# Overlapping quantisation with the down projection, and moving the B/C broadcasts of a Mamba scan

**Trace summary.** One profiled execution on the slowest core, in us unless ns is written; L12 is line 12 of the kernel. 1 busy time (PEld: TensorE's weight loads), 2 busy tenths in 40 slices (PEclk: granted clock), 3 DMA queues, 4 the chain that ended last, 5 costly groups with the idle time before them and its releaser, 6 DMA issues.

```text
span 5555.2 us, 45893 instructions; the slowest of 8 cores (5523.7 to 5555.2 us)
## 1 busy us (share of the span) xinstructions
PE 1640.4 (30%) x7227; PEld 850.8 (15%) x7308; DVE 3922.8 (71%) x10735; ACT 1865.0 (34%) x4106; POOL 207.6 (4%) x380
## 2 busy tenths in 40 slices
PE   0013410321131041032114104101002677775555
PEld 0002200110020020011002002000000223332222
DVE  1332788888888888888888888888886556542221
ACT  0234534343443433344324333432221222232222
POOL 0451000000000000000000000000000000000000
PEclk9998655655575575566557557555555788887777
DMA  7313202310320240041003003001001333214444
GB/s 230 109 60 83 61 0 77 93 32 0 118 84 0 80 122 0 20 141 49 0 6 105 0 0 90 21 0 46 0 0 51 121 107 102 92 33 151 151 152 136
DMA packets 316920, 378.37 MB, mean 68 GB/s; under 512 B 19346, under 2 KB 257042, under 8 KB 314516
## 3 DMA queue, kind: packets, MB, share of 16 engines
q1 hardware_dynamic: 298324, 329.26, 19.1%
q0 software_dynamic: 18304, 46.16, 2.2%
HBM read 329.22 MB, written 46.14 MB: 68 GB/s over the span
## 4 chain that ended last, share of the span: by engine, by line
DVE 40%; issue 16%; PE 16%; DMA 13%; ACT 11%; DVEq 1%; POOL 1%; SPq 0%; ACTq 0%; POOLq 0%
DVE hbuf L609 16%; DVE dbub L602 7%; DVE ypb L623 5%; ACT dAb L593 5%; DVE yA L626 3%; DMA wdqt<-s_wdq 3%; PE psBC L572 3%; PE psBC L579 2%; DMA s_wdq<-wdstg 2%; PE psC L1027 2%; PE psB L1027 2%; PE psI L445 1%; DMA wo_buf<-s_woutT 1%; DMA wch<-s_winT 1%; DMA wqf<-wuT 1%
## 5 line engine op out<-in xcount | busy, mean ns | idle before, releaser
L609 DVE TENSOR_TENSOR_SCAN hbuf<-dAb,dbub 128x256 bf16<-128x256 bf16 x2048 | 1402.3, 685 | 181.4 <-ACT dAb L593 181.3
L626 DVE TENSOR_TENSOR yA<-yA,ypb 128x256 f32<-128x256 f32 x1920 | 816.3, 425 | 204.3 <-DVE ypb L623 6.4
L593 ACT ACTIVATE dAb<-delta_t,alneg 128x256 bf16<-128x256 bf16 x2048 | 905.9, 501 | 12.9 <-DVE hbuf L609 12.6
L572 PE MATMUL psBC<-shstB,ones 1*128 1x256 f32 x256 | 147.8, 677 | 2474.3 <-DVE shstB L569 2474.3
L583 ACT ACTIVATE Bsb<-psBC 128x256 bf16<-128x256 f32 x128 | 49.0, 383 | 1878.4 <-PE psBC L579 1370.6
L602 DVE TENSOR_TENSOR dbub<-du_t,Bsb 128x256 bf16<-128x256 bf16 x2048 | 584.1, 286 | 23.1 <-ACT Bsb L583 19.4
L623 DVE TENSOR_TENSOR ypb<-hbuf,Csb 128x256 bf16<-128x256 bf16 x1920 | 514.3, 268 | 0.0
L572 PEld LDWEIGHTS psBC<-shstB,ones 1*128 1x128 f32 x256 | 61.8, 298 | 2524.8 <-issue 2524.8
L445 PE MATMUL psI<-xnsc,wch 128*128 128x256 bf16 x2048 | 307.2, 316 | 146.7 <-DMA wch<-s_winT 129.6
L1045 DVE TENSOR_TENSOR outsb<-dnsb,smt 128x1024 f32<-128x1024 f32 x16 | 19.6, 1222 | 369.2 <-ACT dnsb L1037 369.2
L445 PEld LDWEIGHTS psI<-xnsc,wch 128*128 128x128 bf16 x2048 | 221.8, 113 | 236.8 <-issue 185.1
(11 more groups left out here) (148 smaller groups left out, 3197.9 us busy)
## 6 DMA issues: line engine op xcount, KB each, us to landing
wch<-s_winT SPq DMA_DIRECT2D x128, 512.0 KB, 4.2
wdqt<-s_wdq SPq DMA_DIRECT2D x64, 1024.0 KB, 5.8
wo_buf<-s_woutT SPq DMA_DIRECT2D x64, 512.0 KB, 4.6
wcf<-w_inT SPq DMA_DIRECT2D x8, 2048.0 KB, 14.5
wab<-wgT SPq DMA_DIRECT2D x32, 512.0 KB, 4.3
wab<-wuT SPq DMA_DIRECT2D x32, 512.0 KB, 4.3
wab<-wdT SPq DMA_DIRECT2D x32, 512.0 KB, 4.2
wqf<-wgT SPq DMA_DIRECT2D x64, 256.0 KB, 3.4
```

The costliest lines, as they stand in the source:

```text
L572: P.op("tensor", lambda t, bk=bk: t.matmul(psBC[bk][:, 0:CH], ones2[64:65, 0:128], shstB[64:65, :], start=True, stop=True), reads=["shB", ...
L593: P.op("scalar", lambda s, q=q, n=n, b=b: s.activation(dAb[b][:], delta_t[p][:, q * CH:(q + 1) * CH], AF.Exp, bias=0.0, scale=alneg[:, q * ...
L609: P.op("vector", lambda v, b=b, b3=b3: v.tensor_tensor_scan(hbuf[b3][:], dAb[b][:], dbub[b3][:], 0.0, ALU.mult, ALU.add), reads=["dA:%d" % ...
L626: P.op("vector", lambda v, q=q, b=b: v.tensor_add(yA[:, q * CH:(q + 1) * CH], yA[:, q * CH:(q + 1) * CH], ypb[b][:]), reads=["yA:%d" % q, ...
```

**Starting point.**

| | before |
|---|---|
| median of 3 runs | 5561.44 us |
| profiled execution | 5556.87 us |
| its span, slowest core | 5555.2 us |
| spans of the 8 cores | 5523.7 to 5555.2 us |
| busy DVE / ACT / PE | 3922.8 / 1865.0 / 1640.4 us |
| scan stage, 450 to 4300 us: DVE busy | 3287.67 us of 3850 |
| last stage, 4985 to 5555 us: DMA busy, moved | 0.45, 148 GB/s |
| last stage: granted TensorE clock | 0.75 |

**Computes.**

```
xn = layernorm(x)
# Mamba block: d_inner 2048, n_state 16, chunks of 256 tokens
xc, res = split(xn @ W_in.T + b_in)
u = silu(causal_conv3(xc) + conv_b)
dlt, Bm, Cm = split(u @ W_x.T, [64, 80])
delta = softplus(dlt @ W_dt.T + b_dt)
dA = exp(delta * A);  dBu = delta * Bm * u          # for each of 16 states
carry = dA * carry + dBu;  y = sum_n(carry * Cm)    # carry is 0 at the start of each chunk
attn = (y * silu(res)) @ W_out.T + b_out
# feed-forward, inner width 4096: activations to 8 bits by row, weights to -1, 0, 1
ffn = bitlinear(silu(bitlinear(xn, w_gate)) * bitlinear(xn, w_up), w_down)
out = x + attn + ffn
```

**Change tried.** In `post_scan` the broadcast is numbered over all chunks (`gg`), is recorded at block 2 of the state before instead of block 8, and the first broadcast of the next chunk is recorded at body 226 of the current one instead of at its own start; `Bsb` and `Csb` get three buffers instead of two. In the last stage the body of a group becomes two generators: `f2_a` (quantise and transpose) and `f2_b` (load, multiply, evict, add, store). `f2_a` of group g+1 is recorded between the steps of `f2_b` of group g, 2 steps for every 3, with a second pair of `guqT` tiles. To make room `tmg` becomes the same tile as `tqg`, and `outsb` the same as `dnsb`.

```diff
--- before.py
+++ after.py
@@ -404,8 +404,8 @@
     dbub = [salloc(mstk, "dbub%d" % i, [128, CH], BF16) for i in range(3)]
     hbuf = [salloc(mstk, "hbuf%d" % i, [128, CH], BF16) for i in range(3)]
     ypb = [salloc(mstk, "ypb%d" % i, [128, CH], BF16) for i in range(4)]
-    Bsb = [salloc(mstk, "Bsb%d" % i, [128, CH], BF16) for i in range(2)]
-    Csb = [salloc(mstk, "Csb%d" % i, [128, CH], BF16) for i in range(2)]
+    Bsb = [salloc(mstk, "Bsb%d" % i, [128, CH], BF16) for i in range(3)]
+    Csb = [salloc(mstk, "Csb%d" % i, [128, CH], BF16) for i in range(3)]
     cva = [salloc(mstk, "cva%d" % i, [128, CH], F32) for i in range(2)]
     cvb = [salloc(mstk, "cvb%d" % i, [128, CH], F32) for i in range(2)]
     cvc = cva
@@ -560,22 +560,25 @@
 
     def post_scan(sc):
         p = sc % 2
+        g0 = sc * 16
         bodies = [(n, q) for n in range(16) for q in range(16)]
         L = len(bodies)
 
-        def emit_bc(n):
-            bk = n % 2
-            e2 = n % 2
-            P.op("vector", lambda v, n=n, p=p: v.stream_shuffle(
-                shstB[64:96, :], BCt[p][64:96, :], [n] * 32),
-                reads=["BCt:%d" % p], writes=["shB"])
+        def emit_bc(gg):
+            n = gg % 16
+            pp = (gg // 16) % 2
+            bk = gg % 2
+            e2 = gg % 3
+            P.op("vector", lambda v, n=n, pp=pp: v.stream_shuffle(
+                shstB[64:96, :], BCt[pp][64:96, :], [n] * 32),
+                reads=["BCt:%d" % pp], writes=["shB"])
             P.op("tensor", lambda t, bk=bk: t.matmul(
                 psBC[bk][:, 0:CH], ones2[64:65, 0:128], shstB[64:65, :],
                 start=True, stop=True),
                 reads=["shB", "ones2"], writes=["BbC:%d" % bk])
-            P.op("vector", lambda v, n=n, p=p: v.stream_shuffle(
-                shstC[64:96, :], BCt[p][64:96, :], [16 + n] * 32),
-                reads=["BCt:%d" % p], writes=["shC"])
+            P.op("vector", lambda v, n=n, pp=pp: v.stream_shuffle(
+                shstC[64:96, :], BCt[pp][64:96, :], [16 + n] * 32),
+                reads=["BCt:%d" % pp], writes=["shC"])
             P.op("tensor", lambda t, bk=bk: t.matmul(
                 psBC[bk][:, CH:2 * CH], ones2[64:65, 0:128], shstC[64:65, :],
                 start=True, stop=True),
@@ -598,7 +601,7 @@
         def emit_dbu(i):
             n, q = bodies[i]
             b3 = i % 3
-            e2 = n % 2
+            e2 = (g0 + n) % 3
             P.op("vector", lambda v, q=q, b3=b3, e2=e2: v.tensor_mul(
                 dbub[b3][:], du_t[p][:, q * CH:(q + 1) * CH], Bsb[e2][:]),
                 reads=["du:%d:%d" % (p, q), "Bsb:%d" % e2], writes=["dbu:%d" % b3])
@@ -631,10 +634,12 @@
         for i in range(L + 2):
             if i < L:
                 n, q = bodies[i]
-                if i == 0:
+                if sc == 0 and i == 0:
                     yield lambda: emit_bc(0)
-                if q == 8 and n + 1 < 16:
-                    yield lambda n=n: emit_bc(n + 1)
+                if q == 2 and n + 1 < 16:
+                    yield lambda n=n: emit_bc(g0 + n + 1)
+                if i == 226 and sc + 1 < NSC:
+                    yield lambda: emit_bc(g0 + 16)
                 yield lambda i=i: emit_dA(i)
                 yield lambda i=i: emit_dbu(i)
             if 1 <= i <= L:
@@ -968,51 +973,57 @@
     f2stk = ExitStack()
     bob = salloc(f2stk, "bob", [128, DM], F32)
     tqg = [salloc(f2stk, "tqg%d" % i, [128, 1024], F32) for i in range(2)]
-    tmg = [salloc(f2stk, "tmg%d" % i, [128, 1024], F32) for i in range(2)]
-    guqT = [salloc(f2stk, "guqT%d" % i, [128, INNER], BF16) for i in range(2)]
+    tmg = tqg
+    guqT = [[salloc(f2stk, "guqT%d_%d" % (gb, i), [128, INNER], BF16)
+             for i in range(2)] for gb in range(2)]
     wdqt = [salloc(f2stk, "wdqt%d" % i, [128, 8 * 512], BF16) for i in range(2)]
     dnsb = [salloc(f2stk, "dnsb%d" % i, [128, DM], F32) for i in range(2)]
     smt = [salloc(f2stk, "smt%d" % i, [128, DM], F32) for i in range(2)]
-    outsb = [salloc(f2stk, "outsb%d" % i, [128, DM], F32) for i in range(2)]
+    outsb = dnsb
     P.op("sync", lambda e: e.dma_start(bob[:], b_out_bc_d.ap()), writes=["bob"], dma=True)
 
-    for g in range(NT // 2):
+    def f2_a(g):
+        gb = g % 2
         mts = (2 * g, 2 * g + 1)
         for j, mt in enumerate(mts):
             for hh in range(4):
                 hb = hh % 2
-                P.op("scalar", lambda s, mt=mt, hh=hh, hb=hb: s.activation(
+                yield lambda mt=mt, hh=hh, hb=hb: P.op("scalar", lambda s: s.activation(
                     tqg[hb][:], gu_bf[:, mt * INNER + hh * 1024:mt * INNER + (hh + 1) * 1024],
                     AF.Identity, bias=csts[:, 2:3], scale=sgu[:, mt:mt + 1]),
                     reads=["gu:%d:%d" % (mt, f2) for f2 in range(hh * 2, hh * 2 + 2)]
                           + ["sgu:%d" % mt, "cst2"],
                     writes=["tqg:%d" % hb])
-                P.op("vector", lambda v, hb=hb: v.tensor_single_scalar(
+                yield lambda hb=hb: P.op("vector", lambda v: v.tensor_single_scalar(
                     tmg[hb][:].bitcast(I32), tqg[hb][:].bitcast(I32), RMASK, ALU.bitwise_and),
-                    reads=["tqg:%d" % hb], writes=["tmg:%d" % hb])
-                P.op("vector", lambda v, mt=mt, hh=hh, hb=hb: v.tensor_single_scalar(
+                    reads=["tqg:%d" % hb], writes=["tqg:%d" % hb])
+                yield lambda mt=mt, hh=hh, hb=hb: P.op("vector", lambda v: v.tensor_single_scalar(
                     gu_bf[:, mt * INNER + hh * 1024:mt * INNER + (hh + 1) * 1024],
                     tmg[hb][:], -384.0, ALU.add),
-                    reads=["tmg:%d" % hb] + ["gu:%d:%d" % (mt, f2) for f2 in range(hh * 2, hh * 2 + 2)],
+                    reads=["tqg:%d" % hb] + ["gu:%d:%d" % (mt, f2) for f2 in range(hh * 2, hh * 2 + 2)],
                     writes=["guqq:%d:%d" % (mt, hh)])
             for gb8 in range(4):
                 for kb in range(8):
                     kk = gb8 * 8 + kb
-                    P.op("tensor", lambda t, mt=mt, kk=kk, kb=kb: t.matmul(
+                    yield lambda mt=mt, kk=kk, kb=kb: P.op("tensor", lambda t: t.matmul(
                         psT[:, kb * 128:(kb + 1) * 128],
                         gu_bf[:, mt * INNER + kk * 128:mt * INNER + (kk + 1) * 128],
                         eye[:], is_transpose=True, start=(kb == 0), stop=(kb == 7)),
                         reads=["guqq:%d:%d" % (mt, kk // 8), "eye"],
                         writes=(["psT"] if kb == 0 else ()),
                         wr_override=(["psT"] if kb == 7 else ()))
-                P.op("scalar", lambda s, j=j, gb8=gb8: s.activation(
-                    guqT[j][:, gb8 * 1024:(gb8 + 1) * 1024], psT[:, 0:1024], AF.Copy,
+                yield lambda j=j, gb8=gb8, gb=gb: P.op("scalar", lambda s: s.activation(
+                    guqT[gb][j][:, gb8 * 1024:(gb8 + 1) * 1024], psT[:, 0:1024], AF.Copy,
                     bias=0.0, scale=1.0),
-                    reads=["psT"], writes=["guqT:%d:%d" % (j, gb8)])
+                    reads=["psT"], writes=["guqT:%d:%d:%d" % (gb, j, gb8)])
+
+    def f2_b(g):
+        gb = g % 2
+        mts = (2 * g, 2 * g + 1)
         for f2 in range(2):
             for kc in range(4):
                 wb3 = kc % 2
-                P.op("sync", lambda e, kc=kc, f2=f2, wb3=wb3: e.dma_start(
+                yield lambda kc=kc, f2=f2, wb3=wb3: P.op("sync", lambda e: e.dma_start(
                     wdqt[wb3][:].rearrange("part (k c) -> part k c", k=8),
                     s_wdq.ap()[kc * 1024:(kc + 1) * 1024,
                                f2 * 512:(f2 + 1) * 512].rearrange(
@@ -1024,31 +1035,43 @@
                     for j, mt in enumerate(mts):
                         ps_ = psB if j == 0 else psC
                         pst_ = "psB" if j == 0 else "psC"
-                        P.op("tensor", lambda t, j=j, kb=kb, k3=k3, wb3=wb3, ps_=ps_: t.matmul(
-                            ps_[:, 0:512], guqT[j][:, kb * 128:(kb + 1) * 128],
-                            wdqt[wb3][:, k3 * 512:(k3 + 1) * 512],
-                            start=(kb == 0), stop=(kb == 31)),
-                            reads=["guqT:%d:%d" % (j, kb // 8), "wdqt:%d" % wb3],
+                        yield lambda j=j, kb=kb, k3=k3, wb3=wb3, ps_=ps_, pst_=pst_, gb=gb: P.op(
+                            "tensor", lambda t: t.matmul(
+                                ps_[:, 0:512], guqT[gb][j][:, kb * 128:(kb + 1) * 128],
+                                wdqt[wb3][:, k3 * 512:(k3 + 1) * 512],
+                                start=(kb == 0), stop=(kb == 31)),
+                            reads=["guqT:%d:%d:%d" % (gb, j, kb // 8), "wdqt:%d" % wb3],
                             writes=([pst_] if kb == 0 else ()),
                             wr_override=([pst_] if kb == 31 else ()))
             for j, mt in enumerate(mts):
                 ps_ = psB if j == 0 else psC
```

(31 more changed lines are left out.)

**Forecast.** The prediction took weight buffers, reloaded only when PE frees them, to pace the last stage and DVE to bound the scan: 5561 - 150 (last stage) - 5 (scan) = 5406 us, range 5362 to 5450 us.

**Outcome.** New time over old: 0.9772, so faster.

The changed kernel takes 5431.72 us (median of 8 runs, 5425.13 to 5453.85); before it is 5560.48 us in the same comparison (8 runs). The ratio is 0.9772, 95% interval 0.9756 to 0.9788. The prediction was 5406 us, range 5362 to 5450.

The account below looks back on a forecast made before the run.

Parts of the forecast that it names:

- 28.5 us: Last stage, each group: time from the previous group's eviction to the first matmul, in which no down-projection matmul runs.
- The sum of the last stage: Last stage: interleaving group g+1's quantising and transposes with group g's matmuls saves 21.5 us in each of seven cycles, 150 us.
- The cycle: Last stage: 5.7 to 6.2 us a weight chunk, 46 to 50 us a group, 48 likeliest, against 69.5 us before.
- The transposes: Last stage: transposes moved among the matmuls add 8 us of PE time to each group.
- The waits for loads: Last stage: PE already waits for weight loads 62.4 us in all, 8 us a group; extra traffic now competes with them.
- The broadcast at block 2 or block 8: Scan: the 160.9 us of DVE's waits for dAb come once for each state at either position.
- The prefetch: Scan, chunk boundaries: 17.0 us of waits for Bsb vanish, but two broadcasts at body 226 make ACT late; net 5 us gained.

**Why the prediction was right in the last stage and wrong in the scan.**

**What made the kernel faster.** It is the order in the last stage. Before, about 29 us of each 69 us cycle passed with no down-projection matmul, while ACT, DVE and PE quantised and transposed two token tiles. (From the last such matmul of a group to the first of the next it is 29.6 to 30.3 us on every core, start to start; the prediction read 28.5 us off rows that are 29.3 us apart, which does not enter its sum.) Recording the quantising and transposing of the next group among the matmuls of this one cut the cycle to 47.8 us and the last stage from 564.3 to 418.1 us. With all tiles of the change kept and only the interleaving taken out, the cycle was 71.4 us and the kernel 5608 us.

**The sum of the last stage: 150 us forecast, 146.2 measured.** The cycle was put at 48 us, by 5.7 to 6.2 us for each of eight weight loads; it measured 47.8, or 5.98 a load. The reason given, that a load starts only when PE frees its buffer and so a longer use adds to it, holds: before each of 49 loads in the steady part SyncE waited for PE's last matmul on the buffer, 4.8 us on average, and with half of the bytes in each load the cycle fell to 41.8 us. The parts were less well sized. The transposes were put at 8 us of PE time a group; by the distances between PE's starts they took about 4 us. Waits of PE for ACT to empty the one transpose tile were left out; they are 5.0 us a group. The waits for loads are 6.2 us, where 8 were expected to grow. These errors cancel; that the cycle came out within 0.2 us is in part luck.

**The clock helped, and was not in the sum.** The granted clock in the steady part was 0.76 before, when PE stood still for the quantising in every cycle; it was 0.97 with the interleaving, and 0.74 when the interleaving was taken out again. Matmuls started 0.43 us apart at the level of 1.2 GHz and 0.216 us apart at 2.4 GHz. By the distances between PE's starts, the 128 matmuls of a group took 31.3 us before and 29.3 us after, and its 64 transposes 6.4 and 4.0 us. So I estimate that at most 4.4 of the 21.3 us a cycle come by the clock; the rest is the overlap itself. The Trainium skill, page "TensorE: Matmul & The Clock Gate", section "What's actually happening", says that the clock is gated by how busy PE has been recently; the three clocks agree.

**The broadcast at block 2 or block 8: forecast as the same, measured as about 23 us slower.** This is the step that failed: "The 160.9 us of waits for dAb come once for each state whether the broadcast stands at q = 2 or q = 8." With the broadcasts at block 8 and all else as changed the kernel took 5408.69 us (ratio to before 0.9716 against 0.9772), and the scan 3685.5 instead of 3708.8 us. With the prefetch (the next chunk's first broadcast, recorded at body 226) taken out as well the two positions still lay 24.4 us apart (3713.0 and 3688.6 us; the second with two `Bsb` and `Csb` instead of three). The forecast looked at the waits for `dAb` alone and put all others at nothing. Those for `dAb` did not even rise; they fell by 21 us, from 182.2 to 161.4 us. Waits for the output projection, `psOut`, rose from 5.8 to 25.6 us, and waits for `lab` and `psBC` appeared. What I missed is what else stands in line behind the broadcast. Its matmul waits for a shuffle on DVE, and its copies on ACT wait for that matmul; PE and ACT take their work in the order of the code. A body is the work on one block of 128 channels of one state, 256 to a chunk. At block 2 of the first states the output projection of the last chunk stands behind that matmul, and PE stood idle for 5.49 us after two of its matmuls, until DVE, which needed the projection's result, reached the shuffle. At body 72, the end of the convolution, ACT is late in any case, for activations and a table load, and DVE's wait there was 4.66 us with the broadcast and 4.85 us without; at body 66 the broadcast costs its own wait of about 1.3 us in every chunk and the long one follows. With only the three of the fifteen broadcasts at these places put back at block 8, the scan recovered 19.1 of the 23.3 us (kernel 5411.44 us): 10.4 us by the bodies at the end of the convolution, 5.8 us by those of the output projection, 3 us spread over the rest. The last 4 us stay open; bodies 128 to 191, where 11 us of the waits for `lab` fall, are 9.3 us longer with block 2, and other bodies give some of that back. The Trainium skill, page "TensorE: Matmul & The Clock Gate", section "Step-by-step: what each phase is for", says that PE pulls weight loads ahead but keeps matmuls in program order; the idle 5.49 us agree, for with the broadcast at block 8 the same projection's next matmuls followed the first two within 0.5 us.

**The prefetch: forecast as 5 us gained, measured as 3 to 4.** The first broadcast of a chunk, recorded at body 226 of the one before, takes the 17 us of waits for `Bsb` away. But most of it returns. With the others at block 2, two broadcasts follow each other at body 226 through one shuffle tile, and DVE waits 11.0 us for the matmuls that read it. With the others at block 8 they stand apart and this wait is absent, but waits for `dAb` and `psOut` rise by 4.4 and 3.3 us. In the scan's length the prefetch is worth 4.2 us with the others at block 2 (3713.0 to 3708.8), and 3.1 us at block 8 (3688.6 to 3685.5). The forecast had the sign and the size. Its reason, that two broadcasts at one place make ACT late and DVE waits for `dAb` instead, did not hold: with the others at block 2, where the two do meet, the prefetch lowered the waits for `dAb`, from 173.4 to 161.4 us. That the size fits is luck.

**Both together.** Forecast: -150 and -5. Measured in the traces: -146.2 in the last stage, -3 to -4 by the prefetch, about +24 by block 2, that is +20.3 in the scan; -130.5 for the mean span, with -4.6 in stretches that the change leaves alone. By medians the kernel went from 5560.48 to 5431.72 us, where 5406 us were forecast; the distance is about the 25 us by which the scan missed its term. The last stage alone, without the scan half, took 5415.15 us.

Left open: why the buffers and merged tiles without the interleaving cost 2.3 us a cycle. PE's waits for ACT to empty the transpose tile grew by 1.6 us a cycle there, from 10.1 to 11.6 us. The merged `tqg` makes ACT wait for DVE's second pass instead of its first, but this was not tried apart. Nor was a second transpose tile, which bears on the 5.0 us a group that PE waits for evictions.

**What to carry to other kernels.**

Where every engine takes its work in the order of the code, a stage that alternates between preparing and multiplying gains from recording the next preparation among this one's multiplications; size the new cycle by what is refilled only after use (here the weight buffers), and not by the time that is hidden. Before moving an operation that crosses engines earlier or later, list for each engine it touches what stands right behind it and who waits for that: an operation which blocks is free where its engines are held up anyway, and dear in front of work that the bottleneck needs soon. A wait that is new in the profile may have merely taken another's place; compare the length of the stage, not the list of waits.

**What the runs showed of the hardware.**

- Halving each down-weight load from 1024 to 512 KB cut the median time from issue to landing from 6.7 to 3.7 us, with two buffers, while the core moved 220 and 154 GB/s in the steady part (core 2). The Trainium skill, page "DMA: Bandwidth & Descriptors", section "Bandwidth", has 6.15 us for 1 MB issued from GpSimd, as the time in which the DMA engines are busy; the 6.7 us here, from issue to landing, from SyncE and beside other traffic, are near it.
- With a steady mix of transposes and matmuls the granted clock stayed at 0.97; with some 29 us of quantising and transposing between the matmuls of two groups it averaged 0.74 to 0.76. With the loads halved, and so without PE's waits for them, it was 1.00.
- Without waits for loads the cycles of the eight cores agree within 0.5 us (41.7 to 42.2, one execution); with them they spread from 46.5 to 49.1 us.
- PE stood idle for 5.49 us ahead of one broadcast matmul, yet DVE took up the projection's result only 1.6 us later (20.6 against 19.0 us after the gating began).
